# Loading the first four row tiles of x as two DMA pieces of two tiles in a graph attention kernel

**Profile.** The page is one execution under the profiler, slowest core; times in us unless marked ns, Lnnn a source line. Parts: engine busy times, 40 slices in busy tenths (PEclk is TensorE's granted clock), DMA queues, the critical chain, the costliest instruction groups (busy, mean ns, idle before and its releaser), DMA issues.

```text
span 202.3 us, 5669 instructions
## 1 busy us (share of the span) xinstructions
PE 193.5 (96%) x2239; PEld 177.6 (88%) x2239; DVE 194.6 (96%) x299; ACT 171.3 (85%) x283; POOL 18.2 (9%) x42
## 2 busy tenths in 40 slices
PE   6899999999999999999999999999999999999990
PEld 6789889998889899999999999999999999999980
DVE  2999999999999999999999999999999999999975
ACT  2499999999996899999943999999908999999451
POOL 1797011000000000000010000000100000010040
PEclk9999999999999999999999999999999999999999
DMA  6999999999999999999999999999999999980002
GB/s 162 405 414 408 408 408 407 428 402 410 404 410 405 406 407 411 406 408 408 408 406 413 410 409 408 409 408 408 407 412 409 408 407 406 412 331 22 0 0 109
DMA packets 20507, 73.40 MB, mean 363 GB/s; under 512 B 2420, under 2 KB 2688, under 8 KB 20224
## 3 DMA queue, kind: packets, MB, share of 16 engines
q1 hardware_dynamic: 19440, 69.74, 86.9%
q0 software_dynamic: 608, 3.16, 3.8%
q10 hardware_dynamic: 432, 0.13, 0.3%
HBM read 70.91 MB, written 2.11 MB: 361 GB/s over the span
## 4 chain that ended last, share of the span: by engine, by line
PE 84%; DVE 13%; DMA 1%; issue 1%; DVEq 0%
PE ps L445 55%; PE ps L448 28%; DVE w L843 4%; DVE bst L736 3%; DMA xs<-in_x 1%; DVE mv L742 1%; DVE w L759 1%; PE ps L447 1%; DVE gs L850 1%; DVE shift L749 0%; DVE both L933 0%; DVE cqp L766 0%; DVE cp L805 0%; DVE both L946 0%; DVE cqp L769 0%
## 5 line engine op out<-in xcount | busy, mean ns | idle before, releaser
L445 PE MATMUL ps<-gs,w 128*128 128x258 f16 x1024 | 173.5, 273 | 0.4 <-DVE mean_rows L863 0.2
L448 PE MATMUL ps<-gs,w 128*128 128x129 f16 x1024 | 172.9, 220 | 0.0
L843 DVE SCALAR_TENSOR_TENSOR w<-cp,cqp,ring 128x1024 f32<-128x1024 f32 x124 | 152.5, 1293 | 0.0
L583 ACT ACTIVATE junk<-ring 128x2048 bf16<-128x2048 int32 x64 | 121.4, 1906 | 0.0
L445 PEld LDWEIGHTS ps<-gs,w 128*128 128x128 f16 x1024 | 99.9, 98 | 14.2 <-issue 0.8
L448 PEld LDWEIGHTS ps<-gs,w 128*128 128x128 f16 x1024 | 100.1, 98 | 0.4
L649 ACT COPY both<-ps 128x516 f32<-128x516 f32 x12 | 6.4, 597 | 14.1 <-PE ps L448 14.1
L343 POOL DMA_DIRECT2D out<-en x3 | 1.6, 533 | 143.4 <-DVE en L887 143.4
L583 ACT ACTIVATION_READ_ACCUMULATOR junk<-ring 128x1 f32 x64 | 12.6, 196 | 0.0
L330 POOL TENSOR_SCALAR w<-xs,rstd,shift 128x128 f32<-128x128 f32 x24 | 11.9, 507 | 5.4 <-DVE shift L749 5.0
L573 ACT ACTIVATE gs<-hs,vf 128x129 f16<-128x129 f32 x32 | 11.3, 395 | 0.1
(11 more groups left out here) (86 smaller groups left out, 79.6 us busy)
## 6 DMA issues: line engine op xcount, KB each, us to landing
ring<-in_adjT SPq DMA_DIRECT2D x128, 512.0 KB, 15.6
cp<-c_scratch POOLq DMA_DIRECT2D x1, 1536.0 KB, 10.7
out<-en POOLq DMA_DIRECT2D x3, 512.0 KB, 7.1
xs<-in_x SPq DMA_DIRECT2D x4, 256.0 KB, 4.0
xs<-in_x SPq DMA_DIRECT2D x1, 1024.0 KB, 6.5
out<-both SPq DMA_DIRECT2D x2, 256.0 KB, 2.0
wT_sb<-in_wT ACTq DMA_DIRECT2D x1, 64.0 KB, 4.0
ww<-in_W ACTq DMA_DIRECT2D x1, 64.0 KB, 4.4
```

The source lines that it names most:

```text
L445: nc.tensor.matmul(ps[:, i, 0:2 * D], hi, gs[:, jb, :], start=(jb == 0), stop=False)
L448: last = nc.tensor.matmul(ps[:, i, 0:D], lo, gs[:, jb, 0:D], start=False, stop=(jb == T - 1))
L583: nc.scalar.activation(junk[:, pair % 2, :, :], slots(n, 2), ACT.Square, bias=-0.5, accum_out=bits[:, s * (T // 2) + pair:s * (T // 2) + p ...
L843: nc.vector.scalar_tensor_tensor(w[:, jb % WR, :], cp[:, bass.ds(s * SC, SC)], cqp[:, jb, 1:2], slots(n, 1)[:, 0, :], ALU.max, ALU.mult).t ...
```

**Old kernel.**

| what | value |
| --- | --- |
| time, median of 3 runs (lowest, highest) | 204.11 us (204.0, 204.14) |
| the profiled execution: its time, its span | 203.93 us, 202.3 us |
| TensorE, VectorE, ScalarE, GpSimd busy | 96%, 96%, 85%, 9% |
| granted TensorE clock | full in all 40 slices |
| chain that ended last, by engine | PE 84%, DVE 13%, DMA 1%, issue 1% |
| DMA, mean over the span | 363 GB/s |

**Reference program.**

```python
h = jnp.maximum(_layernorm(x, axis=-1), 0.0)      # x: 4096 x 128
h = h @ W                                         # W: 128 x 128
s1, s2 = h @ a[:128, 0], h @ a[128:, 0]
e = jax.nn.leaky_relu(s1[:, None] + s2[None, :], negative_slope=0.2)
scores = jnp.where(adj > 0, e, NEG_INF)           # adj: 4096 x 4096, int32
out = x + jax.nn.elu(jax.nn.softmax(scores, axis=1) @ h)
```

**Change tried.** The first piece of x, four row tiles, is issued as two pieces of two tiles each. The first DMA then carries tiles 0 and 1, the second tiles 2 and 3, and each has its own semaphore, for which VectorE waits at the piece's first tile. For each partition a piece of two tiles is 1 KB of adjoining memory where one of four is 2 KB. All later DMAs of SyncE stand one place further back in its program.

```diff
-    CHUNK = (4, 4, 4, 4, 16)
+    CHUNK = (2, 2, 4, 4, 4, 16)
     C = len(CHUNK)
```

**Estimate beforehand.** The prediction took one serial chain, from the first DMA of x through VectorE to TensorE, to bound the kernel where the change acts. It summed 204.11 - 0 + 0.15 = 204.26 us and predicted 204.25 us, range 203.9 to 204.65.

**After the run.** Change in run time: +0.38%.

With the change the kernel takes 204.79 us (median of 7 runs, 204.45 to 205.27), and the kernel before takes 204.13 us in the same comparison (7 runs, 203.94 to 204.22). The ratio is 1.0038, 95% interval [1.0026, 1.005]: about 0.7 us slower. The profiled execution took 204.53 us with a span of 202.8 us, against 203.93 and 202.3 us before.

What follows compares the result with a forecast made beforehand.

Steps and rivals of the forecast that it cites:

- The direction: Whole kernel: slower, expected at 204.25 us, with a chance of 0.16 for slower by over 0.2%.
- the sum: Whole kernel: 204.11 - 0 + 0.15 = 204.26 us, the 0.15 from a loss of 0.1 to 0.3 at tiles 4 to 7.
- the likeliest outcome: Whole kernel: time within 0.2% of the kernel before, chance 0.78.
- the stretch is one serial chain: First DMA of x, then VectorE without a gap until TensorE at 27.13 us: early VectorE shifts move the end equally.
- two tiles come 0.3 to 0.5 us sooner: First piece of x: VectorE starts at about 3.5 us and finishes group 0 some 0.2 us earlier, at best 0.44.
- this gain meets a wait for tiles 4 to 7: VectorE after group 0: tiles 4 to 7 land at 5.12 us now, so under 0.1 us can be won.
- queueing would hide part of the later issue: DMA of tiles 4 to 7, issued 0.47 us later: VectorE starts on them at 5.2 to 5.5 us, losing 0.1 to 0.3.
- the later pieces have slack enough: Pieces of x after tiles 4 to 7: slack of 0.3 us or more.
- the mask blocks are far ahead of their use: Mask block loads: far ahead of their use, with no separate size given.

**Why the prediction was wrong.**

The prediction was 204.25 us, in a range of 203.9 to 204.65; the kernel took 204.79 us. The direction was right. The size was not: the sum held a loss of 0.15 us where the measured one is about 0.7, and the likeliest outcome was put as no difference beyond 0.2%.

**Main cause.** The change puts one more DMA at the head of SyncE's queue, and the later pieces of x land later: in each trace of the change two or three of them land after the moment at which VectorE wants them. When a spare DMA of 512 bytes was put behind an uncut first piece, the kernel took 1.0039 times as long [1.0022, 1.0056]; with the change it was 1.0038 [1.0026, 1.005]. So an extra DMA costs the whole loss by itself, within these intervals, with x left uncut and no 1 KB runs. What it does to the transfers behind it is seen in the traces and not explained.

**That the stretch is one serial chain, so that a shift of VectorE's early work shifts the end: right.** Four profiled executions had an extra place in SyncE's queue and pieces of four tiles behind it: two of the change, one with the first piece cut by partitions, and one with the spare DMA. In them the first weight block (17.50 us before) started 0.48, 1.46, 0.99 and 1.70 us later, and the spans were 0.5, 1.5, 1.0 and 1.7 us longer. From the first weight block on, the shift came through in full; ahead of it VectorE can win back up to 0.46 us, as is said below.

**That two tiles come 0.3 to 0.5 us sooner, and that this gain meets a wait for tiles 4 to 7: right.** The first piece landed 2.6 us after its issue instead of 3.0, and VectorE started at 3.51 us instead of 3.93. It was done with the moments of group 0 0.33 us sooner (the estimate was 0.2). It then waited 0.78 us for tiles 4 to 7, 0.75 us in a second trace.

**That queueing would hide part of the later issue, so that VectorE would start on tiles 4 to 7 at 5.2 to 5.5 us: wrong.** This is the term that was mis-sized. They were issued 0.47 us later and took 3.8 us to land as before (3.7 in the second trace), so queueing hid little or nothing of the slot: VectorE started on them at 5.66 us, and at 5.53 us in the second trace, 0.48 and 0.35 us later than before. The sum had counted a loss of 0.15 us.

**That the later pieces have slack enough: wrong.** The prediction put their slack at 0.3 us or more and counted nothing for them in the sum, though a shift of one slot, 0.47 us, is already more than that. The last piece was issued 0.48 us later and took 7.3 us to land instead of 6.5, and the DMA engines moved 320 GB/s from 5 to 8 us instead of 414. That is 0.28 MB less, or by estimate 0.28 MB / 414 GB/s = 0.7 us of transfer. With the slot it would make up the 1.2 us by which the piece landed later, but the second trace shows that there is more to it: it moved as much, 262 GB/s against 261 in the first 10.47 us, and the last piece landed 1.0 us later still.

In the first trace VectorE waited 0.39 us for the last piece. This second wait cost nothing at the end: from the start of group 4's moments to the first weight block VectorE took 7.50 us instead of 7.96, which gave back 0.46 us. That was no chance of one trace. The stretch took 7.49 us in each of the three other traces with a wait for tile 16, and 7.89 to 7.96 us in the four without one, the kernel before among them. In the second trace the waits for tiles 12 and 16 were 0.41 and 0.90 us, more than is given back, and the first weight block came 1.46 us late. So the first wait costs 0.35 to 0.48 us in these two traces, and the later ones add between nothing and 1.1 us. The median loss of 0.7 us lies between.

**That the mask blocks are far ahead of their use: right.** In the traces of the change and of the spare DMA no weight block waited for one.

**What the place in the queue alone decides, and what stays open.** With tiles 2 and 3 moved to ScalarE's queue, so that SyncE's later DMAs had their old places, one traced execution had no wait behind the first, moved 412 GB/s from 5 to 8 us, and started its first weight block at 17.51 us. But the runs of that kernel were spread from 203.77 to 205.42 us, ratio 1.0013 [0.9992, 1.0033], and those of the kernel before on the same chip from 203.62 to 205.02, so the cure is suggested and not proved. Why the DMA engines move less from 5 to 8 us with an additional DMA ahead is not settled: it was 320 and 321 GB/s with the change, and 349 GB/s with the spare DMA. Small runs are not what it takes: with the spare DMA x has none, and with tiles 2 and 3 on ScalarE's queue, where they are still there, it was 412 GB/s. Why the later pieces land up to 1.3 us apart in two traces of the same kernel is open too.

**What to carry to other kernels.**

Splitting the first load lets the consumer begin sooner, but the gain ends at the next wait; write down, for every later piece, when it lands and when it is wanted, and where the slack is less than one issue slot (0.47 us here, with under 0.1 us of slack) count the slot in full. Here one more DMA ahead of the others delayed those behind it, even one of 512 bytes, and moving a large piece to another queue delayed the first ones instead (2.6 to 3.7 us). Where the stretch is a chain, one wait for data can move the end by its full length or, as the wait of 0.39 us did here, by nothing, and its size can change from run to run. So read two traces before saying which piece is to blame.

**What the runs showed of the hardware.**

- DMA throughput at the start depended on what stood in the queue: 414 GB/s from 5 to 8 us before, 320 and 321 with the change, 343 with the first piece cut by partitions, 349 with the spare DMA, 412 with tiles 2 and 3 on the other queue, 361 with tiles 4 to 7 there. The share of busy time was 0.99 to 1.07 in all of these. With tiles 8 to 15 as one piece it was 321 GB/s at a share of 0.92.
- Two DMAs over 64 partitions took 0.58 and 0.57 us to issue, two over 128 with the same bytes 0.39 and 0.42. It is not settled that the partitions are the reason: the DMA over 128 partitions right behind the two halves took 0.58 us as well.
- Twice the bytes in one DMA came later than in two DMAs: 8 tiles as one piece, issued at 2.26 us, landed after 7.1 us, while the two pieces of four with the change, issued at 2.26 and 2.73 us, took 3.9 and 4.9 us in the first trace and 4.2 and 6.2 us in the second. The last of the 8 tiles was there at 9.3 us against 7.6 and 8.9.
- The two short VectorE operations that write fp16 (`cqp`) took 0.39 and 0.39 us before, 0.16 and 0.31 us with the change. These are VectorE's rows and two GpSimd rows of the kernel before, at that time:

```profile
13.04 0.39 DVE L766 TENSOR_SCALAR cqp<-cqf 128x16 f16<-128x16 f32 x1
13.47 0.39 DVE L769 SCALAR_TENSOR_TENSOR cqp<-cqf,cqp 128x16 f16<-128x16 f32 x1
```

```profile
12.95 0.45 POOL L330 TENSOR_SCALAR w<-xs,rstd,shift 128x128 f32<-128x128 f32 x1
...
13.38 0.45 POOL L330 TENSOR_SCALAR w<-xs,rstd,shift 128x128 f32<-128x128 f32 x1
```

  Both VectorE operations end 0.03 us after a GpSimd one does (13.43 and 13.40, 13.86 and 13.83). The Trainium skill, "SBUF — State Buffer", section "SBUF: two separate sides", says that VectorE and GpSimd share a pair of ports, which one of them locks for a whole instruction; on VectorE's side this holds for operations in a mode that uses two ports or, against a GpSimd instruction that reads SBUF, with two inputs in SBUF. The second row has two such inputs; whether the first runs in such a mode no row shows. The rows fit a lock, but no run here isolated it. It would be most of the 0.46 us that VectorE won back after its wait: the two rows are 0.31 us shorter. All eight traces of this case go the same way. In the four with a wait for tile 16 the first of the two operations took 0.15 or 0.16 us and started within 0.01 us of the end of a GpSimd instruction (13.84 and 13.85 us with the change), and in the four without one it took 0.37 to 0.39 us and ended 0.03 to 0.04 us behind such an end.
